# Two attention layers and four experts: batch 1's first 512 tokens sorted by expert, the last block halved, the first loads reordered

### What is the reference?

```python
# x: (2, 1024, 128) f32
x = layernorm(x + attention0(x))        # 8 heads of 16, causal; scores + head_scales * q_proj * k_proj
# feed-forward layer
x = x + mla_attention(rmsnorm(x))       # 16 heads of 8, latent of 64, rotary, causal
h = rmsnorm(x)
top = argmax(h @ gate_w.T + gate_b)     # one of 4 experts for each token
x = x + (relu(h @ W1[top].T + b1[top]) @ W2[top].T + b2[top])    # 128 -> 512 -> 128
out = layernorm(x)
```

### Which lines change?

Block (1, 0) joins the sorted experts, with seven tiles of 128 rows; only block (1, 1) stays dense. The new set's tiles use the query and key buffers that attention group 9 has left, and its small tables a part of `sin`. The last block's last expert, moments, normalisation and output are done in two halves of two tiles. At the start, the second to fourth loads of the transposed input wait for the weights, ScalarE copies the key weights, the second stores of blocks 1 to 3 (the channels that the first groups don't need) come behind the first loads of group 0, and PE runs 40 dummy matmuls ahead of the first row maxima. The scheduler's positions and costs are other numbers, and so the order of the steps within attention also changes.

```diff
-SORTED = [(0, (0, 1))]
+SORTED = [(0, (0, 1)), (1, (0,))]
...
-MOST = {"scores": 3, "row maxima": 2, "turns": 3, "side": 4}
+MOST = {"scores": 3, "row maxima": 2, "turns": 1, "side": 4}
...
+LAST = (B - 1, 1)
+def halves_of(b, i, e=E - 1):
+    return [(0,), (1,)] if (b, i) == LAST and e == E - 1 else [()]
+def tiles_of_half(half):
+    return range(2 * half[0], 2 * half[0] + 2) if half else range(4)
...
-            out += [("expert", b, i, e, t) for t in range(4)] + [("pick_up", b, i, e)]
+            for half in halves_of(b, i, e):
+                out += [("expert", b, i, e, t) for t in tiles_of_half(half)] + [("pick_up", b, i, e, *half)]
...
-READY = [[(7.45, 7.85), (7.98, 8.28)], [(11.03, 11.23), (12.1, 12.2)]]
-BY_ROWS = [(8.54, 11.6)]
+READY = [[(7.39, 7.79), (7.79, 8.09)], [(11.09, 11.29), (12.1, 12.2)]]
+BY_ROWS = [(8.33, 11.52), (11.2, 12.3)]
...
-EXPERTS = [[(7.9, 9.7), (9.7, 11.4)], [(11.8, 12.53), (13.0, 14.0)]]
+EXPERTS = [[(7.9, 9.7), (9.7, 11.4)], [(11.51, 13.15), (13.0, 14.0)]]
...
-WARM = 7
+WARM = 5
+AWAKE = 40
...
-SPLIT_ON_DVE = (3,)
+SPLIT_ON_DVE = ()
...
+        old_q = qs[:, LAST_OF_SLOT % SLOTS, :].bitcast(F32)
+        old_k = ks[:, LAST_OF_SLOT % SLOTS, :, :].rearrange("p h t -> p (h t)").bitcast(F32)
...
             for n in range(NB):
+                if n == 1:
+                    sp.wait_ge(wqkv_in, 16)
                 sp.dma_start(feat[:, 512 * n:512 * n + 512], a["xT"][:, 512 * n:512 * n + 512]).then_inc(features_in[n], 16)
...
                     sp.dma_start(dst[:, 0:own].rearrange("a c t -> c a t"), parts[0:own, M % PARTS, :, :]).then_inc(stored_first[M], 16)
-                    sp.dma_start(dst[:, own:C].rearrange("a c t -> c a t"), parts[own:C, M % PARTS, :, :]).then_inc(stored[M % PARTS], 16)
+                    if M == 0:
+                        store_rest(M)
                     return
...
+                    if step_of_rest == (kind, *args):
+                        for M in range(1, 4):
+                            store_rest(M)
                     load(sp, *args)
...
+                if F == 0 and u == MAX_ORDER[F][0]:
+                    wait_bank("max", F, u)
+                    for _ in range(AWAKE):
+                        pe.matmul(bank[:, 0, 0, 0:P], identb[:, :], cmask[:, 0, :], start=True, stop=True, skip_group_check=True)
...
+            act.wait_ge(wqkv_in, 16)
+            act.copy(wk[:, :], w_qkv[:, C:2 * C]).then_inc(wk_copied, 1)
...
-            link(dve.tensor_copy(wk[:, :], w_qkv[:, C:2 * C]))
...
                 elif kind == "out":
-                    b, i = args
-                    sp.wait_ge(done["layer_norm"], nth("layer_norm", 2, b, i))
-                    sp.dma_start(tiles(o_view, b, i), tiles(xn, b, i)).then_inc(out_done, 16)
+                    b, i, *half = args
+                    sp.wait_ge(done["layer_norm"], nth("layer_norm", 2, b, i, *half))
+                    own = slice(TB * b + 4 * i + tiles_of_half(half)[0], TB * b + 4 * i + tiles_of_half(half)[-1] + 1)
+                    sp.dma_start(o_view[:, own, :], xn[:, own, :]).then_inc(out_done, 16)
```

More of the change, by code:

```diff
@@ L99 @@
 PIECES = 4
+LAST_OF_SLOT = NF - SLOTS
 def exp_steps():
@@ L234, in ready, with half_of_tile, first_tile_of @@
             ("feed", "hat1", b, i), ("feat", "hat1", b, i), ("gate", b, i), ("pick", b, i)]
+LAST = (B - 1, 1)
[3 more added lines that the diff above has]
+    return range(2 * half[0], 2 * half[0] + 2) if half else range(4)
+def half_of_tile(b, i, e, t):
+    return [half for half in halves_of(b, i, e) if t in tiles_of_half(half)][0]
+def first_tile_of(b, i, e, t):
+    return tiles_of_half(half_of_tile(b, i, e, t))[0]
 def experts(b, i):
@@ L244, in experts @@
             e = c // HC - 1
-            out += [("expert", b, i, e, t) for t in range(4)] + [("pick_up", b, i, e)]
+            for half in halves_of(b, i, e):
+                out += [("expert", b, i, e, t) for t in tiles_of_half(half)] + [("pick_up", b, i, e, *half)]
     return out
 def results(b, i):
-    return [("moments", 2, b, i), *root("result", b, (i,)), ("layer_norm", 2, b, i), ("out", b, i)]
+    parts = [[("moments", 2, b, i, *half), *root(f"result{half[0]}" if half else "result", b, (i,)), ("layer_norm", 2, b, i, *half), ("out", b, i, *half)]
+             for half in halves_of(b, i)]
+    return [step for steps in zip(*parts) for step in steps]
 def by_rows(s):
@@ L345 @@
 AFTER_ISSUE = {PE: 0.17, DVE: 0.0, ACTE: 0.0, POOL: 0.0, SP: 2.2}
-SOONER_BY = {'ones': 0.36, 'x12': 0.22, 'turnmax': -0.44, 'tile_hidden': 0.46, 'root': 0.34, 'hat': 0.65, 'tile_out': 0.65, 'square': -0.02, 'v_out': -0.17, 'evac': 0.28, 'rank': -0.14, 'moments': -0.25, 'lat_turn': 0.1, 'row_turn': 0.02, 'sorted': -0.41, 'pv': -0.01, 'collect': 0.18, 'v_proj': 0.21, 'feat': -0.33, 'hidden': -0.1, 'hat0': 0.32, 'tile_relu': 0.28, 'row_feat': 0.31, 'residual': -0.9, 'rank_made': 0.68, 'x1': -0.08, 'lat_copy': 0.07, 'copy_v': 0.91, 'lat_moments': 0.04, 'pick': -0.21, 'hi': -0.33, 'lat_norm': 0.27, 'pick_up': 0.21, 'partners': 0.48, 'store': -0.58, 'tile_store': -1.03, 'load': 0.18, 'bring': -0.12, 'halves': -0.21, 'tile_sum': -0.11, 'relu': 0.42, 'lat_feat': -0.02, 'r1': 0.02, 'turn': -0.07, 'out': -0.04, 'pads': -0.55, 'lo': -0.09, 'y': -0.07, 'gate': 0.13, 'rotate': -0.33}
+SOONER_BY = {'ones': -1.05, 'x12': 0.14, 'turnmax': -0.22, 'tile_hidden': -0.18, 'tile_out': 0.65, 'rank': -0.08, 'moments': -0.19, 'pv': -0.01, 'collect': -0.24, 'feat': -0.21, 'hidden': -0.1, 'hat0': 0.17, 'tile_relu': 0.38, 'residual': -1.02, 'rank_made': 0.47, 'x1': -0.1, 'copy_v': 0.91, 'lat_moments': -0.41, 'pick': -0.39, 'lat_norm': 0.76, 'partners': 0.81, 'tile_store': -0.28, 'load': 0.69, 'bring': 0.79, 'halves': -0.6, 'lat_feat': -0.08, 'turn': -0.18, 'out': 0.63, 'pads': 0.12, 'y': -0.07, 'gate': 0.45, 'square_sum': 0.1, 'lat_turn': 0.09, 'relu': 0.01, 'weights': 0.49, 'hat': -0.07, 'feed': -0.03, 'rotated': -0.44, 'moe_weights': 0.1, 'layer_norm': 0.27, 'b2_parts': 0.13, 'tile_sum': 0.3, 'r1': -0.47, 'scatter': 0.31, 'hi': 0.11, 'power': -0.03, 'latent': -0.05, 'places': 0.42, 'evac': 0.06, 'mid': -0.31, 'combine': 0.21, 'expert': 0.17, 'collected': 0.21, 'lo': 0.33}
 URGENT = 0.6
 FEED, BACKLOG = 0.22, 3.3
-STAY = 0.1
-SP_IDLE = 2.2
+STAY = 0.0
+SP_IDLE = 1.6
 COSTS = {"rank": (PE, 0.7), "places": (DVE, 2.8), "scatter": (POOL, 1.27), "sorted": (SP, 0.4),
@@ L365 @@
          "partners": (POOL, 2.4), "quiet": (PE, 0.0)}
+REST_BEHIND = ("load", 1, 0, 0)
 def queue_of_load(F, k, half):
@@ L402, in costs @@
     if kind == "store" and step[1] < 4:
-        return [(SP, 0.8)]
+        return [(SP, 0.65 if step[1] else 1.3)]
+    if kind in ("pick_up", "layer_norm", "moments") and step[4:]:
+        return [(DVE, COSTS[kind][1] / 2)]
     if kind == "r1":
@@ L517, in needs @@
         i = blocks[-1]
-        return [{"x1": ("moments", 0, b, i), "result": ("moments", 2, b, i), "latent": ("lat_moments", b, i),
+        return [{"x1": ("moments", 0, b, i), **{f"result{half[0]}" if half else "result": ("moments", 2, b, i, *half) for half in halves_of(b, i)}, "latent": ("lat_moments", b, i),
                  "rms1": ("square_sum", b, i)}[of]]
@@ L544, in needs @@
     if kind == "pick":
-        return [("gate", *a)]
+        return [("gate", *a)] + [("mask_made",)] * (a[0] == 1 and a not in DENSE)
     if kind == "hidden":
@@ L550, in needs @@
         turn = 4 * DENSE.index((b, i)) + c // HC - 2
-        own = [("hidden", *a)] + [("tile_store", s, rows_of_tiles(s) - 1) for s in range(len(SORTED))]
+        own = [("hidden", *a), ("tile_store", 0, rows_of_tiles(0) - 1)]
         return own + ([("expert", *DENSE[turn // 4], turn % 4, 3)] if turn >= 0 else [])
@@ L555, in needs @@
     if kind == "pick_up":
-        return [("expert", *a, 3), ("pick", *a[:2]), ("bias", *a[:2])]
+        return [("expert", *a[:3], tiles_of_half(a[3:])[-1]), ("pick", *a[:2]), ("bias", *a[:2])]
     if kind == "bias":
@@ L580, in needs @@
         return [("collect", sorted_set(*a), t) for t in range(len(tokens_of(sorted_set(*a))))] + [("x12", *a)]
+    if kind == "rank" and a[0]:
+        return [("pick", SORTED[a[0]][0], i) for i in SORTED[a[0]][1]] + [("rank_made",), ("mask_made",)]
     if kind == "rank":
@@ L602, in needs_of_rows @@
     if kind == "bring":
-        return [("places", s), ("lo", 15), ("moe_weights",)] + before("tile_hidden", 2)
+        own = [("places", s), ("lo", 15), ("moe_weights",)] + before("tile_hidden", 2)
+        return own + [("tile_hidden", s - 1, rows_of_tiles(s - 1) - 1)] * (s > 0 and j < 2)
     if kind == "sorted":
-        return [("scatter", s, t) for t in range(n)] + [("lo", 15), ("v_proj", 1, 1, 1)]
+        return [("scatter", s, t) for t in range(n)] + ([("scores", LAST_OF_SLOT, NU - 1)] if s else [("lo", 15), ("v_proj", 1, 1, 1)])
     if kind == "row_turn":
@@ L631, in user_of_bank @@
         return "turns"
-    if kind == "proj" or kind in READER and not (kind == "expert" and step[4]):
```

(77 more changed lines are left out.)

95 lines of the change are left out of this document (54 added, 41 removed).

### What does the profiler show before the change?

The page is one execution under the profiler, slowest core; times in us unless marked ns, Lnnn a source line. Parts: engine busy times, 40 slices in busy tenths (PEclk is TensorE's granted clock), DMA queues, the critical chain, the costliest instruction groups (busy, mean ns, idle before and its releaser), DMA issues.

```text
span 505.8 us, 10239 instructions
## 1 busy us (share of the span) xinstructions
PE 452.3 (89%) x3683; PEld 218.6 (43%) x3699; DVE 371.0 (73%) x720; ACT 324.0 (64%) x508; POOL 193.6 (38%) x282
## 2 busy tenths in 40 slices
PE   7377899999999999989899899898999999799993
PEld 4233333445543433433323243432354555278663
DVE  4599988888982899987889889999778112418454
ACT  4134365667779677875887778767777898533440
POOL 9632135237566238444413133537223233602000
PEclk9789999999999999997999999999999999989999
DMA  3994152150212202111110111002200000100001
GB/s 109 220 233 141 49 168 71 57 227 17 78 35 63 65 1 83 47 43 55 34 53 14 54 35 49 19 26 81 60 13 7 19 18 12 43 0 1 21 22 41
DMA packets 32210, 30.13 MB, mean 60 GB/s; under 512 B 7441, under 2 KB 28049, under 8 KB 31890
## 3 DMA queue, kind: packets, MB, share of 16 engines
q1 hardware_dynamic: 29778, 27.04, 18.6%
q10 hardware_dynamic: 1872, 1.39, 1.6%
q0 software_dynamic: 512, 1.05, 0.7%
HBM read 20.58 MB, written 9.31 MB: 59 GB/s over the span
## 4 chain that ended last, share of the span: by engine, by line
PE 62%; DVE 15%; ACT 8%; issue 4%; POOL 3%; DMA 3%; SPq 3%; another core or an unknown queue 1%; ACTq 0%; DVEq 0%; POOLq 0%
PE ps L1525 15%; PE ps L1508 10%; DVE mparts L2012 9%; PE ps L1488 9%; PE ps L1599 6%; PE ps L1659 6%; ACT pr L1728 5%; PE ps L1589 3%; PE ps L1703 2%; PE ps L1691 2%; PE ps L1583 2%; PE ps L1536 2%; SPq L1071 2%; PE ps L1481 1%; PE ps L1562 1%
## 5 line engine op out<-in xcount | busy, mean ns | idle before, releaser
L1728 ACT ACTIVATE pr<-ps 128x1024 f32<-128x1024 f32 (+1 forms) x240 | 219.9, 939 | 85.5 <-PE ps L1508 82.9
L2012 DVE TENSOR_REDUCE mparts<-ps 128x2 f32<-128x1024 f32 (+2 forms) x228 | 245.5, 1117 | 33.8 <-PE ps L1488 31.8
L1525 PE MATMUL ps<-pr,vs 128*32 128x512 f32 (+3 forms) x1152 | 116.3, 495 | 1.8 <-POOL pr L1304 1.0
L1488 PE MATMUL ps<-ks,qs 61*128 61x512 bf16 (+7 forms) x576 | 103.2, 330 | 6.2 <-DVE mparts L2012 2.4
L1508 PE MATMUL ps<-qs,ks 64*128 64x512 bf16 (+7 forms) x560 | 94.7, 329 | 13.2 <-ACT pr L1728 4.3
L1304 POOL TENSOR_SCALAR_AFFINE_SELECT pr<-pr 128x512 f32<-128x512 f32 x96 | 60.8, 638 | 112.5 <-ACT pr L1728 112.1
L1508 PEld LDWEIGHTS ps<-qs,ks 64*128 64x128 bf16 (+1 forms) x576 | 29.9, 95 | 81.9 <-DVE mparts L2012 29.2
L1488 PEld LDWEIGHTS ps<-ks,qs 61*128 61x128 bf16 (+1 forms) x576 | 33.2, 96 | 40.2 <-DVE mparts L2012 14.2
L1525 PEld LDWEIGHTS ps<-pr,vs 128*32 128x32 f32 x1152 | 25.8, 108 | 41.2 <-issue 33.1
L1851 ACT ACTIVATE work<-ps,b 128x512 f32<-128x512 f32 x32 | 21.4, 687 | 25.3 <-PE ps L1659 21.1
L1599 PEld LDWEIGHTS ps<-w,work 128*128 128x128 f32 x256 | 30.3, 192 | 5.3 <-issue 5.3
(11 more groups left out here) (181 smaller groups left out, 594.0 us busy)
## 6 DMA issues: line engine op xcount, KB each, us to landing
qs<-scr0q SPq DMA_DIRECT2D x48, 64.0 KB, 2.3
qs<-scr1q SPq DMA_DIRECT2D x84, 32.0 KB
ks<-scr1k SPq DMA_DIRECT2D x84, 32.0 KB
ks<-scr0k SPq DMA_DIRECT2D x30, 64.0 KB, 2.2
scr1q<-parts SPq DMA_DIRECT2D x4, 384.0 KB, 2.6
scr1k<-parts SPq DMA_DIRECT2D x4, 384.0 KB, 2.6
ks<-scr0k ACTq DMA_DIRECT2D x18, 64.0 KB, 4.1
feat<-in_xT SPq DMA_DIRECT2D x4, 256.0 KB, 4.7
```

What stands on the lines that cost most here:

```text
L1488: last = pe.matmul(bank[:, k, h, :], queries(F, 0, 2 * k + h0 + h, i * P, P), keys(F, 0, 2 * k + h0 + h, 512 * c, w), start=not diagonal, ...
L1525: last = pe.matmul(ps[VW * h:VW * (h + 1), PVB, lo:lo + n], vs[:, F % VSLOTS, j, VW * h:VW * (h + 1)], pr[:, st % PSLOTS, h, 0:n], start=( ...
L1728: act.activation(heads, scores_at(F, v), ACT.Exp, scale=GROUPS[F][0].scale).then_inc(exped, 1)
L2012: last = dve.tensor_reduce(heads, bank, AX_X, ALU.max)
```

### How fast was the old version?

| what | value |
|---|---|
| median of 3 runs | 513.21 us (510.22 to 515.05) |
| profiled execution | 507.52 us, span 505.8 us |
| PE busy | 452.3 us, 89% of the span |
| DVE busy | 371.0 us, 73% |
| ACT busy | 324.0 us, 64% |
| POOL busy | 193.6 us, 38% |
| mean granted clock of PE | 0.977 |
| PE's share of the chain that ended last | 62% |

### What happened to the run time?

The edit cost 0.81% of the run time.

The changed kernel took 515.07 us in the median of 32 runs (512.55 to 518.6), the kernel before 511.16 us (507.26 to 515.13): ratio 1.0081, 95% interval 1.0062 to 1.0100, 4 us slower. I had forecast 501.3 us. Each ratio here is formed from the fast runs of both kernels, so it is not exactly the quotient of the medians beside it.

The account below looks back on a forecast made before the run. The prediction took TensorE's matmuls to bound the kernel at the dense experts. From 513.2 us it took 9.9 (sort), 1.5 (start) and 1.5 (halved last block), then added 1 for gaps and reordering: 501.3 us, range 495.5 to 508.5.

Parts of the forecast that it names:

- TensorE is the bound behind attention: Dense experts, 443 to 498 us: the chain of waits was taken to be almost wholly TensorE's matmuls.
- the sort takes 9.9 us off it: Block (1, 0)'s experts: 28.0 us dense replaced by 17.4 us of seven tiles and some 0.7 us of ranks on TensorE.
- I expect nearly all of it at the end: Behind attention: dense second block follows attention, tiles cover its normalisation, sort lies under last attention steps; nearly all 9.9 us gained.
- Start, 1.5 us to be gained: Kernel start: one 0.62 us queue issue leaves, first loads stop sharing DMA engines with rest stores, warmer clock; 1.5 us.
- The dummies' warmer clock: Kernel start: dummy matmuls warm TensorE's clock; counted within the start's 1.5 us, with no size of its own.
- Halved last block, 1.5 us: Kernel tail: half of last pick-up and moments (0.57 + 0.44 us), half the last normalisation and transfer go; 1.5 us in all.
- The reordered steps, 1 us of loss with the gaps: Attention's new step order and gaps in the tile pipeline, waiting on ScalarE, VectorE and GpSimd: 1 us added together.
- The case against that I had named: Behind attention: late sort, TensorE idle about 10 us, tiles unfilled, few us lost by reordering; 515 us; slower by over 1%: 0.04.

### Why was the prediction wrong?

The forecast was 501.3 us (495.5 to 508.5) from 513.2 us; measured were 515.07 us against 511.16 us, 4 us slower.

**The main cause: the sort of block (1, 0) cost more in waiting than it took off TensorE.** With the sort alone undone, and the order of attention kept, the kernel took 507.0 us, ratio 0.9935 to the kernel before. Against the 1.0081 of the change that is 1.46%, about 7.5 us (give or take 1.9 from the two intervals), so the sort is a loss by itself and not a gain. What was lost is waiting: without dense work of this block nothing was ready for TensorE when attention ended.

**TensorE is the bound behind attention, and the sort takes 9.9 us off it: the size was nearly right.** From 438 to 513 us the tiles' layers, turns and biases were busy for 8.1 + 8.1 + 1.9 + 1.6 = 19.7 us, against 29.9 + 29.6 = 59.5 us for two dense blocks in the kernel without this sort, 29.8 us for one; the ranks took 0.4 us more. That is 9.7 us less. A tile came every 2.75 us where I had taken 2.5.

**"I expect nearly all of it at the end": this step failed.** I had taken the second block for cover of the sort, and the tiles for cover of the second block's normalisation. Neither was there in time. Block (1, 0)'s gate product came at 437.9 us, in the last microsecond of attention, not at 428.7 as in the kernel before, as the first half of the last attention group was copied out at 424.6 us and not at 413.5. From there it took VectorE until 443.9 us to pick and place, GpSimd until 450.8 us for four scatters and the first expert weights; SyncE issued the load back from 452.1 us, and its first rows landed 2.9 us later, at 455.0 us. The first tile ran at 460.8 us, behind six slow instructions of the dense first layer in TensorE's order. Block (1, 1)'s rows were normalised by 451.9 us; GpSimd's scatters ended at 450.79 us and VectorE's part of that normalisation at 450.74 us, as VectorE had worked on batch 0 until 448.8 us, so that neither alone held it back. In between TensorE had nothing to do. It waited 7.3 us once, 13.6 us in all from 438 to 507 us, while the kernel with the sort undone shows no wait in this part. Dense work of block (1, 0) needs its normalised rows and nothing else; it had been the filler, in the kernel before with 12 instructions even inside attention.

**The lower clock added about 4 us to the waits.** TensorE's granted clock was 1.00 until 442 us, 0.92 in the next two microseconds, and 0.50 from 444 to 460 us; six instructions of the first layer took 5.3 us and not 2.6, the gate product 1.87 us and not 1.05. With 166 dummy matmuls in the waits the clock stayed at 1.00 from 438 to 460 us, the six took 2.8 us, and the tail shrank from 74.9 to 71.2 us in the trace; the timed ratio, 1.0023 (0.9976 to 1.0071) against 1.0081, makes that likely and not certain. The Trainium skill's page "TensorE: Matmul & The Clock Gate", section "HAM oscillation — how this bites in real kernels", describes work that starts cold behind each wait for data; the trace agrees in that TensorE ran at 0.50 behind the wait of 7.3 us, but it had fallen to that at 444 us, before this wait began at 444.6 us.

The terms close roughly: 13.6 us of waits and about 4 us of clock (2.7 for the six, 0.8 for the gate product, the rest for smaller products), less 9.7 us of work, are 7.9 us, and the tail without the sort was 8.0 us shorter (66.9 against 74.9). With the sort still computed but no tile waiting for it (the tiles took other rows and a fixed expert) the kernel took 505.6 us, ratio 0.9885 (0.9830 to 0.9940), 10 us (give or take 3) below the change: the wait for the sort is most of the loss. But that is only 0.5% under the kernel with this block dense, within the intervals, and TensorE still waited 6.6 us in it and its granted clock was 0.63 from 444 to 452 us. So the 9.9 us were not to be had whole even with the sort's answer at hand; the gaps between tiles take a part that I had put under 1 us.

**Start, 1.5 us to be gained: wrong in sign.** I saw that the stores of the channels not yet needed left the path in front of the loads, and that was so: TensorE's first row maxima began at 22.35 us, not 23.64. I did not ask who waits for the moved stores. ScalarE's next cast needs their buffer; it stood until the store had landed, at 25.8 us, TensorE stood 3.9 us behind it, and the loads behind the stores in the queue came later too, so that the first exponential came at 45.9 us instead of 39.5. The dummies' warmer clock, a part of the 1.5 us, doesn't show: from 15 to 40 us the granted clock was 0.80 before and after. With only these stores put back the kernel took 510.4 us, ratio 0.9989, 0.92% or 4.7 us (give or take 1.6) faster than the change. With the whole start put back it took 511.4 us; the rest of the new start is worth little either way.

**Halved last block, 1.5 us: right by the trace, 1.3 us.** From the last matmul to the end it was 505.8 - 498.2 = 7.6 us before and 513.0 - 506.7 = 6.3 us after.

**The reordered steps, 1 us of loss with the gaps: mis-sized.** If the parts add up, 4.1 us = 7.5 (sort) + 4.7 (rest stores) - 1.3 (halves) - 6.8, and the last term, found by difference alone, is what the other changes, above all the new order of attention, gave. It was not run by itself. The kernel with the whole old start, where the other changes stay, took 1.1 us more than the kernel before; by that the term is 1.1 - 7.5 + 1.3 = -5.1, so that I can say 5 to 7 us gained where I had reckoned with a loss, and no more. A part of it may be a wait of ScalarE for 5.2 us at the end of attention in the profile before, 436.6 to 441.9 us, whose reason the profile doesn't show and which is absent after; TensorE stood 3.8 us behind it, and there too its clock fell, to 0.50 from 442 to 444 us.

The case against that I had named, the sort's answer only after attention and TensorE idle for about 10 us, at 515 us, is what happened at the end of the kernel; TensorE stood 13.6 us. That its 515 us is also the measured time is luck: it started from 513.2 us and not from 511.2, it counted a loss by the new order of attention, where by difference 5 to 7 us were gained, and it left out the 4.7 us of the rest stores. I gave slower by over 1% 0.04 and within 1% 0.11. The error lay in the odds: I took the gate time of the kernel before (428.7 us) for that of the kernel after, and did not lay the sort's chain beside the time left in attention.

### What carries over to other kernels?

Work that is taken off the busiest engine pays only if something else is ready when that work used to run. Write the new work's chain from its first input to its first instruction on that engine (here 17 us, from the gate product to the first sorted rows in place, and 23 us to the first tile) against the time that other work covers; if it doesn't fit, the dense work was the filler and its saving turns into idle time, here with the lower clock behind it. And for every transfer that is moved later, ask who waits for its buffer, not only who no longer waits for its queue slot.

### What did the runs show of the hardware that I had not expected?

TensorE's clock fell without one long wait: from 440 to 444 us it was busy for 0.69 + 1.13 us of 4, with no wait over 1.7 us, and it was granted 0.50 from 444 us on. 114 dummies, of which the last ended 2.3 us before the next real matmul, did not help the dense first layer: the clock was still 1.00 until 454 us, then 0.60 and 0.50, and the six instructions took 5.5 us, as without dummies (5.3 us). With the gap closed they took 2.8 us.

Four scatters by indirect DMA held GpSimd 0.95 to 1.26 us each, and with the waits and two weight copies between them they spread over 6.1 us (444.7 to 450.8), right in front of the normalisation that TensorE waited for. They did not hold it back alone, as VectorE's part was ready only 0.05 us before them. The Trainium skill's page "DMA: Bandwidth & Descriptors", section "SWDGE vs HWDGE vs iDMA", says that for DMAs issued from GpSimd a core of it computes the descriptors in software; the busy time of GpSimd at each issue agrees.
